# Two attention phases written out step by step, with placements and normalisation on ScalarE and the probabilities' low part made by VectorE from PSUM

### Which function is being tuned?

```python
def attention(x, context, Wq, Wk, Wv, Wo, bo):      # HEADS 8, then 16
    q = (x @ Wq).reshape(B, Nq, HEADS, 64)
    k = (context @ Wk).reshape(B, 77, HEADS, 64)
    v = (context @ Wv).reshape(B, 77, HEADS, 64)
    attn = softmax(einsum('bihd,bjhd->bhij', q, k) * 64 ** -0.5)
    return einsum('bhij,bjhd->bihd', attn, v).reshape(B, Nq, HEADS * 64) @ Wo + bo
x = x + attention(layernorm(x), ctx, ...)
```

### What does the change do?

Per step, the low part of the transposed probabilities was GpSimd's subtraction of two SBUF tiles, both written by ScalarE (pT_hi and a plain copy pT). Now ScalarE writes pT_hi alone, and VectorE subtracts it from the PSUM bank itself. Normalising a token tile goes from VectorE to ScalarE (with a shift, minus mean times rstd, made once per batch by VectorE), and so do the placements into kdiag and vdiag, key and value part now in two successive steps. The V fold takes four uses of the misc bank in place of three (chunks 0 and 4, then 1, 2, 3), two chunk-products each instead of 3, 4 and 1, so each pass has 8 fold pieces instead of 7. TensorE waits for the particular evictions that it needs instead of for all earlier ones. The hardware loop of a1 is written out.

```diff
-        V_USES = [(c, min(2, NCH - c)) for c in range(0, NCH, 2)]
+        V_USES = [(0, NCH - 1)] + [(c,) for c in range(1, NCH - 1)]
...
 # ScalarE
-                for dst in (pT_hi, pT):
-                    act.activation(dst[:, k % 2, 0:CPB * P], probT_bank[0][:], ACT.Copy)
-                    ins = act.activation(dst[:, k % 2, CPB * P:PW], probT_bank[1][:, 0:PW - CPB * P], ACT.Copy)
-                ins.then_inc(pT_copied, 1)
+                act.activation(pT_hi[:, u % 2, 0:CPB * P], probT_bank[0][:], ACT.Copy).then_inc(pT_hi_done, 1)
+                act.activation(pT_hi[:, u % 2, CPB * P:PW], probT_bank[1][:, 0:PW - CPB * P], ACT.Copy).then_inc(pT_hi_done, 1)
...
+            def normalise(u):
+                b, _, t = place(u)
+                if u % NT == 0:
+                    act.wait_ge(shift_done, b + 1)
+                if u >= 2:
+                    act.wait_ge(misc_written, use_at["prep", u - 2 if u % NT >= 2 or groups == 1 else u - NT - 2] + 1)
+                i = b * NT + t
+                act.activation(xn[:, u % 2, :], pr.x[:, i, :], ACT.Identity, bias=minus_mr[:, i:i + 1],
+                               scale=pr.rstd[:, i:i + 1]).then_inc(xn_ready, 1)
...
+            for k in range(U + LAG_T):
+                if prep_due(k + AHEAD):
+                    prep_hi(misc_bank, k + AHEAD)
+                if ("setup", k // NT + 1, k % NT) in use_at:
+                    fold_hi(k // NT + 1, k % NT)
+                if k >= LAG_T:
+                    probT_copy(k - LAG_T)
+                if prep_due(k + AHEAD + 1):
+                    normalise(k + AHEAD + 1)
+                if k < U and k % NT == PLACE_AT and k // NT + 2 < passes:
+                    for dst, src in k_parts(k // NT + 2):
+                        act.activation(dst, src, ACT.Copy)
+                if k < U and k % NT == PLACE_AT + 1 and k // NT + 2 < passes:
+                    for dst, src in v_parts(k // NT + 2):
+                        ins = act.activation(dst, src, ACT.Copy)
+                    ins.then_inc(vdiag_ready, 1)
+                if k < U:
+                    exp(k)
 # VectorE
-                dve.tensor_scalar(xn[:, k % 2, :], pr.x[:, b * NT + t, :], pr.mean[:, bass.ds(b * NT + t, 1)],
-                                  pr.rstd[:, bass.ds(b * NT + t, 1)], ALU.subtract, ALU.mult).then_inc(xn_ready, 1)
...
-                        if k % NT == PLACE_AT and not last:
-                            place_k(dve, it, k // NT + 2)
-                            place_v(dve, it, k // NT + 2).then_inc(vdiag_ready, 1)
...
+            def probT_lo(u):
+                for i, (lo, hi) in enumerate(((0, CPB * P), (CPB * P, PW))):
+                    dve.wait_ge(pT_hi_done, 2 * u + i + 1)
+                    ins = dve.tensor_tensor(pT_lo[:, u % 2, lo:hi], probT_bank[i][:, 0:hi - lo],
+                                            pT_hi[:, u % 2, lo:hi].bitcast(F32), ALU.subtract)
+                ins.then_inc(pT_copied, 1)
...
 # order of VectorE in step k
+                if 0 <= k - LAG_RES < U:
+                    residual(k - LAG_RES)
+                if prep_due(k + AHEAD):
+                    prep_lo(misc_bank, k + AHEAD)
+                if k < U:
+                    score_max(k)
+                if 0 <= k - 1 < U:
+                    exp_sum(k - 1)
+                if 0 <= k - LAG_T < U:
+                    probT_lo(k - LAG_T)
+                if ("setup", k // NT + 1, k % NT) in use_at:
+                    fold_lo(k // NT + 1, k % NT)
+                if 0 <= k - 1 < U:
+                    exp_rec(k - 1)
+                if k < U:
+                    score_sub(k)
...
 # GpSimd
-                pool.tensor_tensor(pT_lo[:, k % 2, :], pT[:, k % 2, :], pT_hi[:, k % 2, :].bitcast(F32),
-                                   ALU.subtract).then_inc(pT_lo_done, 1)
```

More of the change, by code:

```diff
@@ L115, in attention_phase, with place, prep_due, prep_count @@
     pairs = heads // 2
-    bodies = B * groups // 2
-    UB = 2 * NT
-    PREPS = NT * (2 // groups)
+    passes = B * groups
+    U = passes * NT
     AHEAD = 2
     LAG_T, LAG_AV, LAG_RES, LAG_ST, LAG_AG, LAG_FIN = 2, 3, 4, 6, 8, 9
-    STEPS = UB + LAG_FIN + 1
-    ROUTER_AT = 12
+    ROUTER_AT = U - NT // 2
     PLACE_AT = NT // 2
[L125 to L136, removed]
+    def place(u):
+        n, t = divmod(u, NT)
+        return n // groups, n % 2, t
+    def prep_due(u):
+        return 0 <= u < U and u // NT % groups == 0
+    def prep_count(u):
+        n, t = divmod(u, NT)
+        return n // groups * NT + t
+    def finishes(u):
+        return 0 <= u < U and u // NT % groups == groups - 1
     with ExitStack() as ctx:
@@ L169, in attention_phase @@
         power = sb("power", [P, NT])
+        minus_mr = sb("minus_mr", [P, B * NT])
+        shift_done, bare_rstd_done = sem("shift_done"), sem("bare_rstd_done")
         if load:
@@ L203, in attention_phase, with evicted @@
         av_bank, misc_bank = pr.bank[6], pr.bank[7]
-        first_bank = [pr.bank[j] for j in (4, 5, 6, 7, 0, 1, 4, 3, 2)]
+        first_bank = [pr.bank[j] for j in (4, 5, 6, 7, 0, 1, 4, 5, 3, 2)]
         CPB = 4
-        V_USES = [(c, min(2, NCH - c)) for c in range(0, NCH, 2)]
+        V_USES = [(0, NCH - 1)] + [(c,) for c in range(1, NCH - 1)]
         SETUP = 2 * KD + len(V_USES)
         assert SETUP <= NT
[L213 to L249, removed]
+        use_at = {}
+        for j in range(SETUP):
+            use_at["setup", 0, j] = len(use_at)
+        for u in range(AHEAD):
+            use_at["prep", u] = len(use_at)
+        for u in range(U):
+            if prep_due(u + AHEAD):
+                use_at["prep", u + AHEAD] = len(use_at)
+            if u % NT < SETUP and u // NT + 1 < passes:
+                use_at["setup", u // NT + 1, u % NT] = len(use_at)
+        def evicted(*use):
+            return use_at[use] + 2
         def vdiag_rows(q, lo, off):
@@ L253, in vdiag_rows, with pass_of, setup @@
             return v[:, :, off:off + NC]
[L255 to L265, removed]
+        def pass_of(n):
+            return n // groups, n % 2, n % groups
+        def setup(pe, bank, n, j):
+            _, _, g = pass_of(n)
             if j < 2 * KD:
@@ L270, in setup, with v_chunks, setup_hi @@
                     mm = pe.matmul(bank[:, bass.ts(k, 2 * NC)], wqT[:, g * GP + pair, bass.ts(kd, P)],
-                                   kdiag[:, q % 2, pair, :, :].rearrange("p o j -> p (o j)"), start=True, stop=True)
+                                   kdiag[:, n % 2, pair, :, :].rearrange("p o j -> p (o j)"), start=True, stop=True)
             else:
-                c0, m = V_USES[j - 2 * KD]
-                for c in range(c0, c0 + m):
+                for i, c in enumerate(V_USES[j - 2 * KD]):
                     inside = [h for h in range(GP) if h * 2 * NC < (c + 1) * P and (h + 1) * 2 * NC > c * P]
                     for h in inside:
-                        mm = pe.matmul(bank[:, bass.ts(c - c0, D)], vdiag[:, q % 2, (h + c) * P:(h + c) * P + P],
+                        mm = pe.matmul(bank[:, bass.ts(i, D)], vdiag[:, n % 2, (h + c) * P:(h + c) * P + P],
                                        wo[:, g * GP + h, :], start=(h == inside[0]), stop=(h == inside[-1]))
             return mm
-        def setup_hi(act, it, bank, q, j):
-            _, p, _ = pass_of(it, q)
+        def v_chunks(v, p, j):
+            chunks = V_USES[j - 2 * KD]
+            return v[:, p, chunks[0]:chunks[-1] + 1:max(chunks[-1] - chunks[0], 1), :], len(chunks)
+        def setup_hi(act, bank, n, j):
+            _, p, _ = pass_of(n)
             if j < 2 * KD:
@@ L286, in setup_hi, with setup_lo @@
                                       scale=float(DH) ** -0.5)
[L287 to L291, removed]
+            hi, m = v_chunks(v_hi, p, j)
+            return act.activation(hi, bank[:, 0:m * D].rearrange("p (c d) -> p c d", c=m), ACT.Copy)
+        def setup_lo(dve, bank, n, j):
+            _, p, _ = pass_of(n)
             if j < 2 * KD:
@@ L296, in setup_lo, with k_parts, v_parts @@
                                                 op0=ALU.mult, op1=ALU.subtract)
[L297 to L315, removed]
+            (hi, m), (lo, _) = v_chunks(v_hi, p, j), v_chunks(v_lo, p, j)
+            return dve.tensor_tensor(lo, bank[:, 0:m * D].rearrange("p (c d) -> p c d", c=m), hi.bitcast(F32), ALU.subtract)
+        def k_parts(n):
+            b, _, g = pass_of(n)
+            return [(kdiag[DH * odd:DH * odd + DH, n % 2, :, odd, :],
+                     kT[DH * odd:DH * odd + DH, g * GP:(g + 1) * GP, bass.ts(b, NC)]) for odd in range(2)]
+        def v_parts(n):
+            b, _, g = pass_of(n)
+            return [(vdiag_rows(n, DH * odd, NC * odd),
+                     vT[DH * odd:DH * odd + DH, g * GP:(g + 1) * GP, bass.ts(b, NC)]) for odd in range(2)]
         OWN = 2 * pairs
@@ L398, in _ @@
                         pe.wait_ge(vdiag_ready, 1)
-                    if j == SETUP - 1:
```

(240 more changed lines are left out.)

106 lines of the change are left out of this document (17 added, 89 removed).

### What did one profiled run look like?

The page is one execution under the profiler, slowest core; times in us unless marked ns, Lnnn a source line. Parts: engine busy times, 40 slices in busy tenths (PEclk is TensorE's granted clock), DMA queues, the critical chain, the costliest instruction groups (busy, mean ns, idle before and its releaser), DMA issues. The chain is left out here.

```text
span 1172.9 us, 19032 instructions
## 1 busy us (share of the span) xinstructions
PE 1029.4 (88%) x6668; PEld 928.1 (79%) x6668; DVE 770.0 (66%) x1889; ACT 447.0 (38%) x964; POOL 503.5 (43%) x529
## 2 busy tenths in 40 slices
PE   7878899849999999999998799999999996809993
PEld 5678799726899999999997689989999996307882
DVE  3589888866576666766745678878978875362221
ACT  3344455333443343333321344544545543302220
POOL 2147678785011001002001255755756775016775
PEclk9899999959999999999999899999999999958997
DMA  9000000022202202202200000000000000915884
GB/s 272 2 1 2 1 1 1 1 73 73 73 3 71 73 1 72 72 0 72 73 1 6 0 1 2 1 1 1 0 0 0 1 1 3 349 57 129 218 208 46
DMA packets 49436, 57.53 MB, mean 49 GB/s; under 512 B 5000, under 2 KB 45520, under 8 KB 49360
## 3 DMA queue, kind: packets, MB, share of 16 engines
q1 hardware_dynamic: 43216, 48.15, 12.9%
q0 software_dynamic: 6144, 8.39, 4.2%
HBM read 43.95 MB, written 12.58 MB: 48 GB/s over the span
## 5 line engine op out<-in xcount | busy, mean ns | idle before, releaser
L1092 ACT ACTIVATE f0.hid<-bank,f0.b 128x512 f32<-128x512 f32 x128 | 88.3, 690 | 230.3 <-PE bank L969 227.2
L84 POOL TENSOR_TENSOR wait_carry<-one 128x1 f32<-128x1 f32 x107 | 22.9, 214 | 310.0 <-DVE f0.xn L1158 149.1
L986 PE MATMUL bank<-f0.w_hi,f0.h_hi 128*128 128x256 f32 x512 | 146.0, 285 | 0.0
L986 PE MATMUL bank<-f0.w_hi,f0.h_lo 128*128 128x256 f32 x512 | 142.8, 279 | 0.0
L986 PE MATMUL bank<-f0.w_lo,f0.h_hi 128*128 128x256 f32 x512 | 142.7, 279 | 0.0
L1177 DVE CAST f0.h_hi<-f0.hid 128x512 fp32r<-128x512 f32 x128 | 56.1, 438 | 123.3 <-ACT f0.hid L1092 123.0
L729 POOL TENSOR_TENSOR a1.ex<-a1.ex,a1.rc 128x616 f32<-128x616 f32 x64 | 77.9, 1217 | 121.5 <-DVE a1.rc L632 121.4
L969 PE MATMUL bank<-f0.xT_hi,f0.w_hi 128*128 128x512 f32 x256 | 101.5, 397 | 8.6 <-DVE f0.w_lo L1171 8.6
L735 POOL TENSOR_TENSOR a1.pT_lo<-a1.pT,a1.pT_hi 128x640 fp32r<-128x640 f32 x64 | 101.6, 1588 | 1.5 <-ACT a1.pT L563 1.5
L969 PE MATMUL bank<-f0.xT_hi,f0.w_lo 128*128 128x512 f32 x256 | 101.7, 397 | 0.0
L969 PE MATMUL bank<-f0.xT_lo,f0.w_hi 128*128 128x512 f32 x256 | 101.5, 396 | 0.0
(11 more groups left out here) (231 smaller groups left out, 2915.9 us busy)
## 6 DMA issues: line engine op xcount, KB each, us to landing
stage<-f_w SPq DMA_DIRECT2D x16, 1024.0 KB, 6.2
f1.w<-f_w SPq DMA_DIRECT2D x48, 256.0 KB, 4.2
x_res<-x_in SPq DMA_DIRECT2D x4, 1024.0 KB, 12.5
xn_rows<-f1c.xn SPq DMA_DIRECT2D x4, 1024.0 KB, 5.4
out<-x_res SPq DMA_DIRECT2D x4, 1024.0 KB, 10.9
stage<-a_wqT SPq DMA_DIRECT2D x1, 1024.0 KB, 5.7
stage<-a_wo SPq DMA_DIRECT2D x1, 1024.0 KB, 9.6
a0.w_next<-a_wk SPq DMA_DIRECT2D x1, 768.0 KB, 9.4
```

Source lines behind the costliest of these rows:

```text
L84: ins = engine.tensor_tensor(spare, self.one[:], self.one[:], ALU.mult)
L986: mm = pe.matmul(y_of(i, t), ht[:, i % RING, bass.ts(t, P)], w2_of(wt, j, f), start=(f == 0 and n == 0 and t % 2 == 0), stop=(f == FT - 1 ...
L1092: act.activation(hid[:, i % 2, :], h_bank[i % 2][:], ACT.Gelu, bias=b1[:, j, f:f + 1]).then_inc(gelu_done, 1)
```

### How fast was the old version?

| quantity | before |
|---|---|
| median time | 1176.93 us |
| profiled execution, its own time | 1174.7 us |
| its span | 1172.9 us |
| busy TensorE matmul / weight load | 1029.4 / 928.1 us |
| busy VectorE (DVE) | 770.0 us |
| busy ScalarE (ACT) | 447.0 us |
| busy GpSimd (POOL) | 503.5 us |
| GpSimd probability low part in a1 (L735) | 64 instructions of 1588 ns |
| GpSimd probability scaling in a1 (L729) | 64 instructions of 1217 ns |

### What was predicted before the run?

TensorE was taken to bound a1's quiet stretches and VectorE a0. Gains of 10 us in a1 and 1 us at each of two phase ends, with a0 even, made 12 us: 1165 us, between 1146 and 1185.

### Faster or slower?

The kernel now needs 0.72% more time.

The changed kernel is slower: 1185.38 us (median of 20 runs, 1179.65 to 1188.01) beside 1174.38 us of the kernel before on the same chip (20 runs), a ratio of 1.0072 with a 95% interval of 1.0056 to 1.0089. The ratio is the recorded comparison of fast runs and not the quotient of the two medians, which is 1.0094. The profiled execution has a span of 1183.7 us against 1172.9.

The account below looks back on a forecast made before the run.

Parts of the forecast that it names:

- placements on VectorE stall TensorE: In a1, key copies on VectorE delay the tokens' low part; TensorE waits 9.7 us in all, three places costing about 17 us.
- TensorE's 4.5 us of waiting for normalised tokens: In a1, TensorE's waits for normalised tokens, counted with the placement stalls as caused by work the change takes off VectorE.
- the gain of a1: In a1, only half of the 17 us and the small waits come back: 10 us.
- the new subtraction by its amount: In a1's 64 steps, 0.69 us plus an estimated 0.25 us per step, together some 60 us of VectorE.
- The first attention (a0) as even: In a0, VectorE is the limit already; about 10 us more work against the same stalls removed, taken as even.
- GpSimd's subtraction and ScalarE's plain copy off the path except at the phase ends: At the two phase ends, removing both gains 1 us each; elsewhere they are off the path.
- The rival in the prediction: VectorE limits every step, its subtraction waiting early; 0.3 us lost in each of 96 steps, 1194 us; slower had chance 0.19.

### Why was the prediction wrong?

The main cause: the change put VectorE's new subtraction, which has to wait for transposes and a ScalarE copy of the same step, ahead of work that TensorE waits for. With the same instructions and only that subtraction moved to the end of VectorE's step, the kernel took 1140.03 us, 0.9707 of the time before; where the change put it, it took 1185.38 us, 1.0072 of it. The place alone cost 43 us by the ratios and 45 us by the medians, more than the 34 to 35 us that the change brings with the subtraction at the end.

- Forecast were 1165 us with a range of 1146 to 1185 and faster with a chance of 0.69; measured were 1185.38 us and a slower kernel.
- That placements on VectorE stall TensorE, and that ScalarE takes that away, was right. With the placements alone put back on VectorE the kernel took 1.0267 of the time before, against 1.0072. The prediction priced three stalls in the second attention (a1) at 17 us; put back into the changed kernel, the six placements there cost 11.6 us in the profiled executions, and all eight of both attentions 16.6 us (23 us by the ratios).
- The prediction took TensorE's 4.5 us of waiting for normalised tokens as another effect of VectorE's load that the change would remove. That was a misreading: the waits lie at the start of a1, ahead of its first scores, and 4.3 us of them stayed with the normalisation on ScalarE.
- The failed step is the one that set the gain of a1: "I therefore give a1 only half of the 17 us and the small waits back, 10 us". It charged the new subtraction by its amount (about 60 us of VectorE in a1, which was right: 692 and 280 ns per step, 62 us) and asked only whether VectorE would be full. The wait ahead of the subtraction, and what stands behind it, had no term in the sum. VectorE was not full: 16.39 of 20 us between 760 and 780 us. Yet a step with token preparation took 5.73 us against 4.82 before, in a circle: transposes of the probabilities, ScalarE's copy, the subtraction, VectorE's eviction of a piece of the next pass's folded weights, and the next token transpose, that needs the same PSUM bank. With only the subtraction and that eviction exchanged on VectorE the kernel took 0.9905 of the time before. Instead of 10 us won, a1 lost 7 us (316.2 to 323.3 us from first to last step).
- The first attention (a0) as even: near, 2.9 us lost (169.6 to 172.5), but by luck. Its reason, that VectorE is the limit there, was wrong: with the same VectorE instructions in the other order a0 took 152.7 us, with more work on VectorE than the kernel before gave it. A busy share of 18.45 of 20 us was no proof of a limit.
- GpSimd's subtraction and ScalarE's plain copy off the path except at the phase ends: the kernel before bears it out, with 1.9 us of TensorE waiting for that subtraction in a1 and 2.3 us in a0. Put back into the changed kernel they are not free of effect: it took 0.9918 of the time before, against 0.9707 with VectorE's subtraction last, and there TensorE waited for the normalisation, which now stands behind four copies in ScalarE's list (3.8 us in 18 waits between 700 and 900 us).
- The rival in the prediction named the wait rightly: the subtraction sits before the reciprocal and the score subtraction and waits for transposes and ScalarE's copy. It had the extent wrong, as VectorE did not become the limit of every step: three steps in a row without token preparation or placement kept 4.56 to 4.57 us. And it left out the eviction for which TensorE waits. Its price, 0.3 us in each of 96 steps and so 1194 us, was a guess. In the changed kernel 2.7 us of the circle lie in series: transposes (0.71 us), copy (0.60), subtraction (0.89) and eviction (0.47) in a row on top of the scores, while TensorE has only the value product to fill it. The order of the changed list, the durations of the transposes and the copy in the trace before, and the estimate of 0.94 us for the subtraction would have given it beforehand.

The Trainium skill, "TensorE: Matmul & The Clock Gate", section "Architectural detail: the array is 16× 32×32, not 1× 128×128", says that ScalarE and VectorE take their queues strictly first in, first out. The trace of the changed kernel agrees: VectorE stood idle for 0.58 us before the subtraction while the fold eviction behind it had had its input for 0.75 us.

Open are the parts that no run took alone: four V pieces instead of three, TensorE's waits for particular evictions, the written-out loop, and the normalisation. Together with the placements they make the 0.9918 of the kernel with the subtraction and the plain copy put back.

### What carries over to other kernels?

When work is moved to another engine, write down what that engine's list then waits for at that place and which other engine waits for what stands behind it; the added busy time is the smaller question. An instruction that depends on this step's late results belongs behind everything that depends only on earlier ones, as long as its own consumer is a step away: here that one move was worth 3.65% of the time before without an instruction changed. A full granted clock and no full engine, with fewer matmuls per stretch than the quiet rate (133 against 157 in 20 us here), point to a circle of waits.

### What did the runs show of the hardware?

A copy of 64 x 308 float32 values on VectorE had no fixed price; it depended on what GpSimd did at the same time. In a1 of the kernel before, where GpSimd's subtraction of 1588 ns ran beside them, twelve key copies took 808 to 1597 ns; with the subtraction gone from GpSimd and the same copies on VectorE they took 317 to 827 ns; ScalarE took 452 to 461 ns for each. One placement of the kernel before:

```profile
762.93 1.22 POOL L729 TENSOR_TENSOR a1.ex<-a1.ex,a1.rc 128x616 f32<-128x616 f32 x1 [1.81 <-DVE a1.rc L632]
763.50 2.44 DVE L306 COPY a1.kdiag<-kT 64x308 f32 x2
764.11 1.64 POOL L735 TENSOR_TENSOR a1.pT_lo<-a1.pT,a1.pT_hi 128x640 fp32r<-128x640 f32 x1
```

The two key copies ended at 765.94, 0.19 us after GpSimd's subtraction. So it was in all six placements of a1 in the kernel before, by 0.17 to 0.19 us. With the placements back on VectorE in the changed kernel, where GpSimd did the scaling and then the bias addition, two key copies took 1.59 to 1.60 us and again ended 0.17 to 0.18 us behind GpSimd; where only the end of the scaling ran beside them, 1.15 to 1.16 us. Two value copies of the same size with no GpSimd instruction beside them took 0.64 to 0.65 us in both kernels. So a key copy on VectorE that met running GpSimd work ended only just after that work, and GpSimd's own instruction was hardly longer for it (1.64 us here, 1.54 to 1.64 us over a1).

The Trainium skill, "GPSIMD Engine Reference", section "1. Specifications", lists GpSimd's SBUF interfaces as shared with VectorE, with contention when VectorE's instruction runs in a 2-port mode or has two SBUF inputs. The longer copies beside GpSimd's work fit that, though these copies have one input, and no trace here shows in which mode they ran.
